# Transformer block on eight cores: order of key and value units, the spreading of the softmax sums, and one eviction moved

## What was changed

Sums: VectorE inverts only the 128x4 sums, and GpSimd copies each inverse to 64 columns (semaphores inverted, widened); rsum keeps one group instead of two. Order: TensorE makes K0 to K3 in a row, then the scores of pairs 0 and 1, then V0 to V3; V3 leaves the first group's turns and takes bank t_ps1 behind K3; Q1 stands where V3 stood. VectorE takes the maxima of pair 0 before K2's low part, and those of pair 1 before K3's, and evicts V1 and V3 among the maxima of group 1. ScalarE copies V7 right after the last turned probabilities of group 3, ahead of three exponentials, instead of behind two of them. The scores' first two products wait only for the high part of K, the third for the low part. The modulation matmuls for the third norm move behind the second scores, and their VectorE part too. The matmuls that fill the wait for inputs go from 8 to 13.

```diff
@@ -31,7 +31,7 @@
 EPS = 1e-5
 Y_EARLY = 4
 
-WARM = {"inputs": 8, "first norm": 2, "h1": 3, "queries": 3, "h2": 3, "softmax": 3, "third norm": 6, "expert's norm": 6}
+WARM = {"inputs": 13, "first norm": 2, "h1": 3, "queries": 3, "h2": 3, "softmax": 3, "third norm": 6, "expert's norm": 6}
 
 
 R_COND, R_NORM, R_FB1, R_EB1 = 0, 1, 7, 15
@@ -43,14 +43,14 @@
 
 
 
-UNITS = [("Q", 0), ("K", 0), ("K", 1), ("K", 2), ("K", 3), ("V", 0), ("V", 1), ("V", 2),
-         ("K", 4), ("V", 3), ("K", 5), ("Q", 1),
+UNITS = [("Q", 0), ("K", 0), ("K", 1), ("K", 2), ("K", 3), ("V", 0), ("V", 1), ("V", 2), ("V", 3),
+         ("K", 4), ("Q", 1), ("K", 5),
          ("K", 6), ("V", 4), ("K", 7), ("V", 5),
          ("C", 0), ("V", 6), ("CT", 0), ("V", 7)]
 
 GROUPS = PAIRS // 2
 
-BETWEEN_TURNS = {1: [("K", 4), ("V", 3), ("K", 5), ("Q", 1)],
+BETWEEN_TURNS = {1: [("K", 4), ("Q", 1), ("K", 5), None],
                  2: [("K", 6), ("V", 4), ("K", 7), ("V", 5)],
                  3: [("C", 0), ("V", 6), ("CT", 0), ("V", 7)]}
 
@@ -124,7 +124,8 @@
         V = sb("V", P, QT, INNER)
         rows = sb("rows", P, 2, P)
         prob, PT = sb("prob", P, 8, S), sb("PT", P, 4, QT, P)
-        negmax, psumr, rsum = sb("negmax", P, H), sb("psumr", P, H), sb("rsum", P, 8, DH)
+        negmax, psumr, inverse = sb("negmax", P, H), sb("psumr", P, H), sb("inverse", P, H)
+        rsum = sb("rsum", P, 4, DH)
         OT = sb("OT", P, PAIRS, P)
 
 
@@ -150,9 +151,9 @@
         o_ps = ctx.enter_context(nc.psum_tensor("o_ps", [P, S], F32))
         u_ps = ctx.enter_context(nc.psum_tensor("u_ps", [P, S], F32))
 
-        unit_bank = {unit: (u_ps, o_ps)[k % 2] for units in BETWEEN_TURNS.values() for k, unit in enumerate(units)}
+        unit_bank = {unit: (u_ps, o_ps)[k % 2] for units in BETWEEN_TURNS.values() for k, unit in enumerate(units) if unit}
         unit_bank.update({("Q", 0): u_ps, ("K", 0): t_ps[1], ("K", 1): o_ps, ("K", 2): t_ps[0], ("K", 3): t_ps[1],
-                          ("V", 0): u_ps, ("V", 1): o_ps, ("V", 2): t_ps[0]})
+                          ("V", 0): u_ps, ("V", 1): o_ps, ("V", 2): t_ps[0], ("V", 3): t_ps[1]})
         mod_bank = [o_ps, o_ps, o_ps]
         h1_ps = [s_ps[3], s_ps[0]]
 
@@ -181,7 +182,7 @@
         wk_hi, wk_lo, wv_hi, wv_lo = sem("wk_hi"), sem("wk_lo"), sem("wv_hi"), sem("wv_lo")
 
         unit_done, unit_hi, unit_read, unit_read_act = sem("unit_done"), sem("unit_hi"), sem("unit_read"), sem("unit_read_act")
-        scored, maxed, exped, summed, spread_done, spread_read = (sem(v) for v in ("scored", "maxed", "exped", "summed", "spread_done", "spread_read"))
+        scored, maxed, exped, inverted, widened, spread_done, spread_read = (sem(v) for v in ("scored", "maxed", "exped", "inverted", "widened", "spread_done", "spread_read"))
         p_turned, p_read, p_read_dve, pv_done, o_read, y_done = (
             sem(v) for v in ("p_turned", "p_read", "p_read_dve", "pv_done", "o_read", "y_done"))
 
@@ -304,6 +305,12 @@
             nc.gpsimd.tensor_tensor(xnb[:, :], xn[:, :], vector(V_BO1), ALU.add).then_inc(xnb_done, 1)
             nc.gpsimd.tensor_tensor(xf[:, :], x[:, 0, :], vector(V_FB2), ALU.add).then_inc(xf_done, 1)
 
+            for g in range(GROUPS):
+                pool.wait_ge(inverted, g + 1)
+                if g > 0:
+                    pool.wait_ge(spread_done, g)
+                nc.gpsimd.tensor_copy(rsum[:, :, :], inverse[:, 4 * g:4 * g + 4].to_broadcast([P, 4, DH])).then_inc(widened, 1)
+
             power(2, N_R1)
 
             pool.wait_ge(inv2_done, 1)
@@ -360,13 +367,13 @@
                 high_weights(wk_in[0], wkhi, wk, wk_hi, 0, two_tiles(k))
             high_unit(("Q", 0))
             high_unit(("K", 0))
+            high_unit(("K", 1))
             high_weights(wv_in[0], wvhi, wv, wv_hi, 0)
-            high_unit(("K", 1))
             high_unit(("K", 2))
+            high_unit(("K", 3))
             exp(0, 0)
-            high_unit(("K", 3))
+            high_unit(("V", 0))
             exp(0, 1)
-            high_unit(("V", 0))
             exp(1, 0)
             exp(1, 1)
             high_unit(("V", 2))
@@ -378,14 +385,16 @@
                 if g < 3:
                     high_unit(units[0])
                 read_turned(lead - 2, 1)
+                if g == 1:
+                    high_unit(units[1])
                 read_turned(other - 2, 0)
                 if g < 3:
                     high_unit(units[2])
                 read_turned(other - 2, 1)
+                if g == 3:
+                    high_unit(units[3])
                 exp(lead, 1)
                 exp(other, 0)
-                if g != 2:
-                    high_unit(units[3])
                 exp(other, 1)
             read_turned(PAIRS - 2, 0)
             read_turned(PAIRS - 1, 0)
@@ -500,11 +509,9 @@
 
             def invert_sums(g):
 
-                slots = slice(4 * (g % 2), 4 * (g % 2) + 4)
+                four = slice(4 * g, 4 * g + 4)
                 dve.wait_ge(exped, 4 * g + 4)
-                if g >= 2:
-                    dve.wait_ge(pv_done, 2 * g - 2)
-                nc.vector.reciprocal(rsum[:, slots, :], psumr[:, 4 * g:4 * g + 4].to_broadcast([P, 4, DH])).then_inc(summed, 1)
+                nc.vector.reciprocal(inverse[:, four], psumr[:, four]).then_inc(inverted, 1)
 
             def read_sums(g):
                 dve.wait_ge(spread_done, g + 1)
@@ -543,26 +550,29 @@
             read_unit(("Q", 0))
             read_unit(("K", 0))
             read_unit(("K", 1))
-            read_unit(("K", 2))
             row_max(0, 0)
             row_max(0, 1)
-            read_unit(("K", 3))
+            read_unit(("K", 2))
             row_max(1, 0)
             row_max(1, 1)
-            read_unit(("V", 1))
+            read_unit(("K", 3))
             for g in range(1, GROUPS):
                 lead, other = 2 * g, 2 * g + 1
                 units = BETWEEN_TURNS[g]
                 row_max(lead, 0)
                 invert_sums(g - 1)
+                if g == 1:
+                    read_unit(("V", 1))
                 row_max(lead, 1)
+                if g == 1:
+                    read_unit(("V", 3))
                 row_max(other, 0)
                 read_unit(units[0])
                 row_max(other, 1)
                 read_unit(units[1])
                 read_sums(g - 1)
                 read_unit(units[2])
-                if g < 3:
+                if g == 2:
                     read_unit(units[3])
                 read_o(lead - 2)
                 read_o(other - 2)
@@ -573,9 +583,8 @@
             read_o(PAIRS - 2)
             read_o(PAIRS - 1)
 
-            for k in (1, 2):
-                dve.wait_ge(mod_ps, k + 1)
-                modulation(k)
+            dve.wait_ge(mod_ps, 2)
+            modulation(1)
 
 
 
@@ -602,6 +611,8 @@
             dve.wait_ge(inv2_done, 2)
             nc.vector.tensor_tensor(e2[:, heads(1), :], e2[:, heads(1), :], spread_keys(i2, 1), ALU.mult).then_inc(nrm2_done[1], 1)
 
+            dve.wait_ge(mod_ps, 3)
+            modulation(2)
             dve.wait_ge(t2_done[1], 1)
             nc.vector.tensor_copy(PT2[:, 2:4, :], turned2(1)).then_inc(t2_read[1], 1)
 
@@ -718,13 +729,15 @@
 
             def scores(p):
 
-                pe.wait_ge(*was_read(("K", p)))
+                pe.wait_ge(unit_hi, splits_before(("K", p)))
                 pe.wait_ge(*was_read(("Q", p // 4)))
                 if p >= 2:
                     pe.wait_ge(exped, 2 * (p - 2) + 2)
                 if p >= 4 and p % 2 == 0:
                     pe.wait_ge(spread_read, p // 2 - 1)
                 for k, (q, key) in enumerate(((Qhi, Khi), (Qlo, Khi), (Qhi, Klo))):
+                    if k == 2:
+                        pe.wait_ge(*was_read(("K", p)))
                     for h in range(2):
                         r = slice(h * DH, (h + 1) * DH)
                         last = mm(s_ps[2 * (p % 2) + h], q[r, p, :], key[r, p, :], start=(k == 0), stop=(k == 2))
@@ -736,7 +749,7 @@
                 bank = probs_bank(p, h)
                 if p == 0:
 
-                    pe.wait_ge(*was_read((("V", 2), ("K", 3))[h]))
+                    pe.wait_ge(*was_read((("V", 2), ("V", 3))[h]))
                 elif p == PAIRS - 1:
 
                     pe.wait_ge(o_read, p - 3 + h + 1)
@@ -757,9 +770,9 @@
             def spread_sums(g):
 
                 pe.wait_ge(exped, 4 * (g + 1) + 1 if g < 3 else 2 * PAIRS)
-                pe.wait_ge(summed, g + 1)
+                pe.wait_ge(widened, g + 1)
                 for k in range(2):
-                    slots = slice(4 * (g % 2) + 2 * k, 4 * (g % 2) + 2 * k + 2)
+                    slots = slice(2 * k, 2 * k + 2)
                     last = nc.tensor.transpose(spread_bank(g)[:, k * P:(k + 1) * P], rsum[:, slots, :], ident[:, :])
                 last.then_inc(spread_done, 1)
 
@@ -816,11 +829,11 @@
                 for k in (1, 2):
                     last = keys_part(i, k)
                 last.then_inc(unit_done, 1)
```

(14 more changed lines are left out.)

## The program it belongs to

```python
# B, S, D, H, DH = 2, 512, 128, 16, 64; cross attention has 32 keys
x = x + xcond(layernorm(x), cond, ctx)
#   h1 = adaln(x, cond);  x = mha(h1, h1, wq, wk, wv, wo, bo) + x      <- the part that the change touches
#   h2 = adaln(x, cond);  x = mha(h2, ctx, ...) + x
#   h3 = adaln(x, cond);  x = glu_ff(h3, ...) + x
x = x + ffn(layernorm(x), ...)      # one expert: relu MLP, then layernorm

def mha(xq, ctx, wq, wk, wv, wo, bo):       # 16 heads of 64
    scores = q @ k.T / sqrt(64)
    out = softmax(scores) @ v
    return out @ wo + bo
```

## Where the time went without the edit

| | |
|---|---|
| time before | 81.26 us (81.25 to 81.71, 3 runs) |
| profiled execution | 81.22 us, span 79.4 us (core 0, the slowest) |
| spans of cores 0 to 7 | 79.4, 77.8, 77.8, 76.8, 77.9, 76.4, 78.2, 78.0 us |
| mean granted clock of cores 0 to 7 | 0.979, 0.998, 0.978, 0.989, 0.990, 0.998, 1.000, 0.978 |
| busy, core 0 | PE 86%, VectorE 63%, ScalarE 44%, GpSimd 19% |
| chain of waits, by engine | PE 53%, VectorE 16%, ScalarE 11%, issue 7%, DMA 4%, GpSimd 3% |
| PE busy from 37.0 to 46.0 us, core 0 | 7.39 of 9.00 us |
| VectorE reciprocal, 128x256, x4 | 1743 ns each |
| VectorE reciprocal, 128x8 | 200 ns |

### Profiler output for the unedited kernel

One profiled execution on the slowest core, in us unless ns is written; L12 is line 12 of the kernel. 1 busy time (PEld: TensorE's weight loads), 2 busy tenths in 40 slices (PEclk: granted clock), 3 DMA queues, 4 the chain that ended last, 5 costly groups with the idle time before them and its releaser, 6 DMA issues.

```text
span 79.4 us, 1373 instructions; the slowest of 8 cores (76.4 to 79.4 us)
## 1 busy us (share of the span) xinstructions
PE 68.5 (86%) x489; PEld 50.0 (63%) x489; DVE 49.9 (63%) x121; ACT 35.3 (44%) x79; POOL 15.2 (19%) x28
## 2 busy tenths in 40 slices
PE   6969998997999889799999389999999597896910
PEld 2245764574788768578557188999867283782900
DVE  0564555969998269994799801953665926356360
ACT  6102549299669909477453940500031580330300
POOL 3060084999700000000000000000020302005020
PEclk9999999999999999999999965999999999999999
DMA  0898899969989100000000000000000000000001
GB/s 24 183 203 232 269 311 321 317 156 205 309 348 392 53 4 0 0 8 4 0 0 0 0 0 0 8 0 0 0 0 0 0 0 0 0 8 0 0 0 33
DMA packets 2310, 6.73 MB, mean 85 GB/s; under 512 B 256, under 2 KB 768, under 8 KB 2048
## 3 DMA queue, kind: packets, MB, share of 16 engines
q1 hardware_dynamic: 2304, 6.65, 28.7%
HBM read 6.58 MB, written 0.07 MB: 84 GB/s over the span
## 4 chain that ended last, share of the span: by engine, by line
PE 53%; DVE 16%; ACT 11%; issue 7%; DMA 4%; POOL 3%; SPq 1%; POOLq 1%; ACTq 0%
PE t_ps L777 7%; PE t_ps L754 6%; ACT prob L344 6%; PE s_ps L730 4%; DMA early<-in_early 4%; DVE negmax L499 4%; PE s_ps L656 4%; DVE Klo L476 3%; PE u_ps L677 3%; PE s_ps L788 3%; ACT Khi L335 3%; PE s_ps L777 2%; PE o_ps L661 2%; PE s_ps L855 2%; DVE rsum L507 2%
## 5 line engine op out<-in xcount | busy, mean ns | idle before, releaser
L344 ACT ACTIVATE prob<-s_ps,negmax 128x512 f32<-128x512 f32 x16 | 11.0, 697 | 5.1 <-DVE negmax L499 5.1
L271 POOL TENSOR_TENSOR rstd<-veps,half 128x1 f32<-128x1 f32 (+1 forms) x6 | 3.6, 603 | 49.8 <-DVE veps L430 49.7
L656 PE MATMUL s_ps<-const-bfloat16-1.0 128*128 128x512 bf16 x31 | 10.7, 483 | 0.8 <-PEq L954 0.8
L499 DVE TENSOR_REDUCE negmax<-s_ps 128x1 f32<-128x512 f32 x16 | 10.3, 673 | 1.3 <-PE s_ps L730 1.3
L352 ACT COPY PT<-t_ps 128x512 f32<-128x512 f32 x13 | 7.6, 587 | 4.4 <-PE t_ps L754 4.4
L777 PE MATMUL t_ps<-PT,V 128*64 128x128 f32 x96 | 7.4, 320 | 1.6 <-ACT V L333 1.6
L754 PE MATMUL t_ps<-ident,prob 128*128 128x128 f32 x56 | 8.5, 276 | 0.0
L777 PEld LDWEIGHTS t_ps<-PT,V 128*64 128x64 f32 x96 | 6.6, 162 | 2.5 <-issue 2.0
L754 PEld LDWEIGHTS t_ps<-ident,prob 128*128 128x128 f32 x56 | 6.5, 141 | 2.5 <-issue 1.9
L507 DVE RECIPROCAL rsum<-psumr 128x256 f32<-128x256 f32 x4 | 7.0, 1743 | 0.0
L656 PEld LDWEIGHTS s_ps<-const-bfloat16-1.0 128*128 128x128 bf16 x31 | 3.5, 121 | 4.1 <-issue 2.9
(11 more groups left out here) (193 smaller groups left out, 140.3 us busy)
## 6 DMA issues: line engine op xcount, KB each, us to landing
context<-in_context SPq DMA_DIRECT2D x1, 1040.0 KB, 10.8
outs<-in_outs SPq DMA_DIRECT2D x1, 1024.0 KB, 17.4
cross<-in_cross SPq DMA_DIRECT2D x1, 768.0 KB, 13.0
ffn<-in_ffn SPq DMA_DIRECT2D x1, 768.0 KB, 19.8
wq<-in_wq SPq DMA_DIRECT2D x2, 256.0 KB, 5.0
wk<-in_wk SPq DMA_DIRECT2D x2, 256.0 KB, 6.3
wv<-in_wv SPq DMA_DIRECT2D x2, 256.0 KB, 6.6
fw<-in_fw SPq DMA_DIRECT2D x1, 512.0 KB, 18.6
```

Of the source, the lines that this page charges most:

```text
L271: nc.gpsimd.tensor_tensor(rstd[:, slot:slot + count], veps[:, slot:slot + count], half[:, 0:count], ALU.pow).then_inc(rstd_done, 1)
L344: nc.scalar.activation(prob[:, head % 8, :], s_ps[bank], ACT.Exp, bias=negmax[:, head:head + 1], accum_out=psumr[:, head:head + 1]).then_i ...
L499: nc.vector.tensor_reduce(negmax[:, head:head + 1], s_ps[2 * (p % 2) + h], AX_X, ALU.max, negate=True).then_inc(maxed, 1)
L656: mm(bank[:, :], ones[:, 0:P], ones, start=True, stop=True)
```

## Expected

The prediction took TensorE's fixed queue to bound the attention, from about 12 to 56 us. Its terms summed to -3.25 us, of which it took 2.7 because two were guesses: 78.6 us, range 76.9 to 80.6.

## Measured

The edit saved 4.6% of the run time.

The kernel after the change takes 77.52 us (77.47 to 77.59), beside 81.25 us before: a ratio of 0.954, 95% interval 0.952 to 0.957. The profiled execution has spans of 74.2 to 75.7 us; core 1 is the slowest now, core 0 was before.

A forecast was written before the change was run, and what follows sets the result against it.

The forecast's parts named there:

- the products of group 3 start 0.9 us earlier: End of group 3: evicting V7 ahead of the exponentials lets the products with V start about 0.9 us earlier.
- half the standstill means no clock drop: Ahead of group 3's products with V: half the standstill, no clock drop expected, about 1.2 us on the slowest core.
- five more filling matmuls gain 0.4 us: At the start: thirteen filling matmuls keep TensorE running, 2.4 GHz before the transposes instead of at 9 us, net gain 0.4.
- They do overrun: At the start: thirteen filling matmuls overrun the gap before the modulation by 0.3 to 1.2 us.
- narrow reciprocals gain 0.85 us: Attention: reciprocal of 1.66 us becomes about 0.2; group 2 waits some 0.6 us less, group 3 about 0.25 more.
- GpSimd's copy was not awaited: In the attention: nothing waits for GpSimd's copy; no size given.
- the new order costs 0.5 us: Start of attention: scores of pair 2 start near 19.4 instead of 18.14; net 0.5 us lost by group 2.
- half the modulation leaves the path: Modulation: one half of its 0.79 us leaves the path, a gain of 0.4 us.
- The feared way to slower: Start: thirteen matmuls at 1.2 GHz delay modulation 1.2 us, standstill before V3 drops clock 1.6 us: 82.2 us; slower 0.07.

## Looking back

### Why the prediction was nearly right

**The main cause is that V7 is evicted ahead of the exponentials of group 3, which shortens TensorE's standstill there and keeps its clock from falling; the second is the start, with 13 filling matmuls instead of 8.** With the eviction alone moved, the kernel before took 79.50 us instead of 81.24 on the same chip, 1.7 us less. With the 13 filling matmuls alone it took 79.91 instead of 81.44 on another chip, 1.5 less. With both it took 78.27 us there: 3.2 us, beside the change's 3.7, which was measured in other executions. All else in the change is worth 1.05 us in the stretches of the profiles: narrow reciprocals and the late wait for K's low part 1.25 gained, the order 0.7 lost, the modulation 0.45 gained. Taken out of the finished kernel one at a time, the parts weigh otherwise: without the early eviction it took 78.84 us, and 80.59 where the clock dropped, with 8 filling matmuls 78.04, and with the wide reciprocals 81.21, because the new order leans on the narrow ones.

**Predicted: the products of group 3 start 0.9 us earlier. Right.** With that eviction alone moved in the kernel before, the stretch from the scores of pair 6 to these products went from 8.89 to 8.07 us; put back in the kernel after, it went from 7.51 to 8.64.

**Predicted: half the standstill means no clock drop, worth 1.2 us. Right in its mechanism, 1.6 us on the core that has it.** In the kernels with a standstill of 1.6 to 1.9 us there, the granted clock fell to about half behind it (0.54, 0.55, 0.62) on six of 24 cores, and the 32 products took 3.05 to 3.62 us; with a standstill of 0.8 us or less, or one filled with matmuls, they took 1.97 us on all 64 cores of eight profiles. Filling leaves every wait as it is, so it is TensorE's standing still that lets the clock fall, not the place in the program. In the kernel before, cores with the drop need 68.4 us from the first product with the keys' low weights to the end, the others 66.8. The 1.2 us was the slowest core's span less that of the slowest core without a drop (79.4 less 78.2), and that one was held back by something else: its queries stood 1.86 us for their weights. As a single step, with 13 filling matmuls in place and the standstill filled, this was worth 0.5 us of time (79.91 to 79.41): with the 13 in place a drop stood on 4 of 32 cores only, and on none with the standstill filled.

**Predicted: five more filling matmuls gain 0.4 us. Near it in the two profiled executions, 1.5 us as a first step.** The slowest core of the kernel after reached its first product with the keys' low weights 0.37 us sooner than that of the kernel before (10.68 and 11.05). Added alone to the kernel before, the five brought 1.5 us (81.44 to 79.91). With 8 of them, some cores entered the first norm at 1.2 GHz and others at 2.4: three filling matmuls took 1.49 or 0.81 us. From the modulation to the first queries it was 4.3 to 5.1 us on nine of 32 cores, eight of them at the slow clock and one standing for its weights, and 2.6 to 3.5 on the others. The Trainium skill, "TensorE: Matmul & The Clock Gate", section "Wait — 56ns, not 53.3ns?", puts back-to-back matmuls of 512 columns at 426.7 ns from start to start while the array is cold and 215.7 once it is warm; the trace agrees, with 0.43 and 0.22 us. With 13, no core of seven profiles took more than 3.1 us for that part. They do overrun, as predicted: the modulation starts near 6 us on most cores instead of near 5.

So the mean of the cores gains next to nothing and the slowest core does: the first product with the keys' low weights comes at 10.2 us in the mean of all cores profiled with 8 and at 10.1 with 13, but on the slowest core of each profile it came at 11.3 to 12.7 us in the four profiles with 8, and at 10.5 to 11.1 in the seven with 13. The drop became rarer too. A mean clock of 0.980 or less, the mark that a drop leaves, stood on 23 of 48 cores of the kernel before and on 4 of 32 with the 13 alone; why the start bears on a drop some 40 us later is not shown.

The prediction read one core's start, but the kernel's time is the slowest of eight cores, and a late start at the slow clock is enough to hold it: with the standstill filled and 8 filling matmuls, a core with its queries at 10.54 us took 79.4 us without any drop, and the kernel stayed at 81.15 us. In the profile of the kernel before, the core at 79.4 us had a late start and a drop, and one with a late start alone 77.8. In the kernel after, the five matmuls bring less: 78.04 us with 8, beside 77.52 with 13 on another chip, the two not measured side by side.

**Predicted: narrow reciprocals gain 0.85 us, in groups 2 and 3 alone. Undersized, and its terms don't stand alone.** With the old order and the early eviction in both kernels, the narrow reciprocals and the late wait for K's low part together shorten the attention from 36.1 to 34.8 us, by 1.25. Group 2 gave 0.71 (0.6 predicted) and group 3 0.55 (0.25 predicted). With the new order, wide reciprocals cost 2.55 us of attention, and the kernel took 81.21 us: 0.45 and 0.55 in groups 2 and 3, and 1.53 in group 1, where V3's eviction stands behind the reciprocal and TensorE stood 2.20 us for it. The prediction priced each part against the kernel before and did not see that the order needs the narrow reciprocal. The reciprocals and the late wait were not separated, but up to the scores of pair 2, where no reciprocal lies, the attention became 0.3 us shorter (7.09 to 6.77), and the first group 0.3 us longer. GpSimd's copy was not awaited on any core of the kernel after, as predicted.

**Predicted: the new order costs 0.5 us. Right in kind, 0.7 in fact.** With the old order put back into the kernel after, the attention took 34.8 us instead of 35.5 and the kernel 77.05 us. The start of the scores of pair 2 was forecast near 19.4 and measured at 19.36, partly by luck: this core began 0.37 us sooner, and the stretch up to these scores grew by 1.56 us (7.10 to 8.66) where 1.26 was forecast.

**Predicted: half the modulation leaves the path, 0.4 us. Right.** The stretch behind the transposes of pair 6 went from 7.26 to 6.81 us on cores without a drop, and the stretch from there to the end stayed at 22.6. No run moved the modulation alone.

**The sum.** The terms summed to 3.25 us, and the prediction gave 2.7 as two of them were guesses; 3.7 came. In the two profiled executions the span fell by 3.76 us: the start 0.4, the drop 1.6, the eviction 0.8, reciprocals and late wait 1.25, modulation 0.45, less 0.7 for the order. What the sum lacked is 0.4 us in the drop and 0.4 in the reciprocals, and the rounding took another 0.55 off.

**The feared way to slower did not come.** Its own terms give 81.8 us, not the 82.2 that was written: 1.6 us for the drop and 1.6 for a start 1.2 late instead of 0.4 early, on top of 78.6. The filling matmuls ended 1.9 us later, but at the higher clock already, and the standstill before V3 is there, 0.81 us, and no clock fell on it. With the wide reciprocals a longer one, 2.20 us in group 1, did bring the drop on three of eight cores, 1.6 us each.

### What to carry to other kernels

Read the granted clock and the milestones of every core, not only of the slowest: the time is that of the core with the latest start or with a clock drop, or both, and mending one may show nothing. The filled standstill alone brought 0.1 us, and 0.5 us once the start was mended. Where TensorE stands before a long run of matmuls, an eviction moved ahead of work that is not yet needed pays twice, in the wait and in the clock. And price two parts of a change together where one puts an operation in front of what the other waits for: undoing one part of the finished kernel cost 2.55 us, where its own terms gave 0.85.

### What the runs showed of the hardware that was not expected

A standstill of 1.6 us was enough for the clock to fall, but on six of 24 cores only; standstills of 0.8 us ahead of the same products did it on none of the profiled cores. That is less sure than it sounds: with the early eviction in kernels that keep the 8 filling matmuls, three executions without a trace had one or two cores at a mean clock of 0.974 to 0.978, the mark that one drop leaves (core 0 of the kernel before: 0.979), and where it lay in them isn't known. That is 4 of 56 cores. With the early eviction and 13 filling matmuls the lowest of 96 cores had 0.987, and with the standstill filled the lowest of 64 had 0.989. The stretch view's granted clock doesn't show the slow start: it reads 1.00 over the first 9 us of core 0 of the kernel before, while filling matmuls start 0.43 us apart, so there the durations have to be read.
GpSimd copied 128x4 inverses to 128x256 in 0.40 us, beside 1.74 us for VectorE's reciprocal of the same width and 0.17 us for that of 128x4: the reciprocal's cost goes with its width, and widening is cheap on an idle engine.
